# Feed-forward of a Trainium2 kernel: gate and up from seven block products, down in groups of two chunks

## The edit

The two halves of D and the two halves of the tokens make blocks, and gate and up of one chunk are the two halves of a 2 x 2 block product. The change computes it from seven products instead of eight (a Winograd form of Strassen's scheme): four sums and differences of weight blocks (GpSimd, per chunk), four of token blocks (VectorE, per expert), seven products of two 128-row steps and three matmuls, 42 per chunk, in a ring of five PSUM banks, and eight copies and sums of the results (one on ScalarE, seven on VectorE). Silu writes a PSUM bank of its own; the transposes of the next expert's tokens move between the products and share the two banks of the down product. The down product is done after chunks 2, 4, 6, 8 and 10, for two chunks at a time (and the eleventh alone), and VectorE adds each group to an accumulator in SBUF that starts as the residual.

```diff
-    NH = N // T
-    R = 3
-    LN_AT = (0, 1, 3, 4)
+    H = C // 2
+    XT = 4
+    RING = 3
+    NF = E * FC
+    PG1X11, PG2X21, PU2T4, PS2T2, PS4X22, PS3T3, PS1T1 = range(7)
+    ORDER = (PG1X11, PG2X21, PS2T2, PS3T3, PU2T4, PS1T1, PS4X22)
+    BANKS = 5
+    AFTER = {2: ((0, 1),), 4: ((2, 3),), 6: ((4, 5),), 8: ((6, 7),), 10: ((8, 9), (10,))}
+    TURNS = {2: (0, 1), 3: (2, 3), 6: (4, 5), 7: (6, 7)}
+    GROUPS = [g for f in range(FC) for g in AFTER.get(f, ())]
+    NG = len(GROUPS)
...
-        w13_in = sb("w13_in", [P, 2, 2, C, P])
-        w13_hi = sb("w13_hi", [P, R, 2, C, P], F32R)
-        w13_lo = sb("w13_lo", [P, R, 2, C, P], F32R)
+        w13_in = sb("w13_in", [P, 2, 4, H, P])
+        w13_hi = sb("w13_hi", [P, 2, 7, H, P], F32R)
+        w13_lo = sb("w13_lo", [P, 2, 7, H, P], F32R)
...
+        xf = sb("xf", [P, 7, H, T])
+        x_hi = sb("x_hi", [P, 7, H, T], F32R)
+        x_lo = sb("x_lo", [P, 7, H, T], F32R)
+        first = sb("first", [P, T])
+        base = sb("base", [P, T])
+        both = sb("both", [P, T])
...
-        hid = sb("hid", [P, FC, N])
-        gate_ps = [psum(f"gate_ps{n}", [P, T]) for n in range(2)]
-        up_ps = [psum(f"up_ps{n}", [P, T]) for n in range(2)]
-        turn_ps = [psum(f"turn_ps{n}", [P, C, P]) for n in range(2)]
+        hid = sb("hid", [P, 2, 2, T])
+        acc = sb("acc", [P, NT, D])
+        prod_ps = [psum(f"prod_ps{n}", [P, T]) for n in range(BANKS)]
+        silu_ps = psum("silu_ps", [P, T])
...
+        def bank(k, j):
+            return prod_ps[(7 * k + ORDER.index(j)) % BANKS]
...
+        LOW_DVE = ORDER[:4]
+        LOW_POOL = ORDER[4:]
...
+            def weights_low(k):
+                if not exists(k):
+                    return
+                w, hi, lo = w13_in[:, k % 2], w13_hi[:, k % 2], w13_lo[:, k % 2]
+                pool.wait_ge(g_high, k + 1)
+                g_.tensor_tensor(lo[:, 0:2], w[:, 0:2], hi[:, 0:2].bitcast(F32), ALU.subtract).then_inc(g_low, 1)
+                pool.wait_ge(u_high, k + 1)
+                g_.tensor_tensor(lo[:, 2], w[:, 3], hi[:, 2].bitcast(F32), ALU.subtract).then_inc(u_low, 1)
+                pool.wait_ge(u_low, k + 1)
+                pool.wait_ge(g_low, k + 1)
+                g_.tensor_tensor(w[:, 3], w[:, 2], w[:, 3], ALU.add).then_inc(s1_made, 1)
+                pool.wait_ge(s1_made, k + 1)
+                g_.tensor_tensor(w[:, 2], w[:, 0], w[:, 2], ALU.subtract).then_inc(s34_made, 1)
+                pool.wait_ge(s34_made, 2 * k + 1)
+                g_.tensor_tensor(w[:, 0], w[:, 3], w[:, 0], ALU.subtract).then_inc(s2_made, 1)
+                pool.wait_ge(s2_made, k + 1)
+                g_.tensor_tensor(w[:, 1], w[:, 1], w[:, 0], ALU.subtract).then_inc(s34_made, 1)
+                pool.wait_ge(s_high, k + 1)
+                g_.tensor_tensor(lo[:, 3:7], w[:], hi[:, 3:7].bitcast(F32), ALU.subtract).then_inc(s_low, 1)
...
+                    weights_low(k + 1)
+                    low_w2(k)
+                    if f == FC - 1 and e + 1 < E:
+                        for j in LOW_POOL:
+                            tokens_low(e + 1, j)
...
+            def multiply(k, j):
+                e, f = divmod(k, FC)
+                if f == 0:
+                    if j in LOW_DVE:
+                        pe.wait_ge(x_low_dve, len(LOW_DVE) * e + LOW_DVE.index(j) + 1)
+                    else:
+                        pe.wait_ge(x_low_pool, len(LOW_POOL) * e + LOW_POOL.index(j) + 1)
+                if j in (PG1X11, PG2X21):
+                    pe.wait_ge(g_low, k + 1)
+                elif j == PU2T4:
+                    pe.wait_ge(u_low, k + 1)
+                else:
+                    pe.wait_ge(s_low, k + 1)
+                n = 7 * k + ORDER.index(j) - BANKS
+                if n >= 0:
+                    k0, j0 = n // 7, ORDER[n % 7]
+                    if j0 == PS1T1:
+                        pe.wait_ge(up2_made, k0 + 1)
+                    pe.wait_ge({PG1X11: first_copied, PG2X21: gate1_made, PS2T2: base_made, PS3T3: both_made,
+                                PU2T4: up1_made, PS1T1: gate2_begun, PS4X22: gate2_made}[j0], k0 + 1)
+                for c in range(H):
+                    hi, lo = w13_hi[:, k % 2, j, c], w13_lo[:, k % 2, j, c]
+                    pe.matmul(bank(k, j)[:], hi, x_hi[:, j, c], start=(c == 0), stop=False)
+                    pe.matmul(bank(k, j)[:], hi, x_lo[:, j, c], start=False, stop=False)
+                    mm = pe.matmul(bank(k, j)[:], lo, x_hi[:, j, c], start=False, stop=(c == H - 1))
+                mm.then_inc(product, 1)
...
+            def down(e, g):
+                group = GROUPS[g]
+                for n in range(NT):
+                    t = (NG * e + g) * NT + n
+                    if t >= 2:
+                        pe.wait_ge(down_added, t - 1)
+                    if n < 2:
+                        pe.wait_ge(xf_made, turns_before(e, g))
+                    for f in group:
+                        k = e * FC + f
+                        if n in (0, NT // 2):
+                            pe.wait_ge(hid_low1 if n == 0 else hid_low2, k + 1)
...
+                        pe.matmul(down_ps[n % 2][:], hi, w2_hi[:, k % RING, :], start=(f == group[0]), stop=False)
+                        pe.matmul(down_ps[n % 2][:], hi, w2_lo[:, k % RING, :], start=False, stop=False)
+                        mm = pe.matmul(down_ps[n % 2][:], lo, w2_hi[:, k % RING, :], start=False, stop=(f == group[-1]))
+                    mm.then_inc(down_summed, 1)
...
+                    for j in ORDER:
+                        multiply(k, j)
+                        if e + 1 < E and j == PS3T3:
+                            for n in TURNS.get(f, ()):
+                                turn(e + 1, n)
+                    for group in AFTER.get(f, ()):
+                        down(e, GROUPS.index(group))
...
+            def high_g(k):
+                if not exists(k):
+                    return
+                act.wait_ge(w13_loaded[k % 2], 32 * (k // 2 + 1))
+                if k >= 2:
+                    act.wait_ge(product, summed(k - 2, PG2X21))
+                f_(w13_hi[:, k % 2, 0:2], w13_in[:, k % 2, 0:2], ACT.Copy).then_inc(g_high, 1)
...
+            def high_s(k):
+                if not exists(k):
+                    return
+                act.wait_ge(s34_made, 2 * k + 2)
+                if k >= 2:
+                    act.wait_ge(product, summed(k - 2, PS4X22))
+                f_(w13_hi[:, k % 2, 3:7], w13_in[:, k % 2], ACT.Copy).then_inc(s_high, 1)
...
+            def copy_first(k):
+                act.wait_ge(product, summed(k, PG1X11))
+                if k > 0:
+                    act.wait_ge(gate1_made, k)
+                    act.wait_ge(base_made, k)
+                f_(first[:], bank(k, PG1X11)[:], ACT.Copy).then_inc(first_copied, 1)
...
+                    copy_first(k)
+                    high_g(k + 1)
+                    high_u(k + 1)
+                    silu1(k)
+                    high_s(k + 1)
+                    if more:
+                        for n in TURNS.get(f, ()):
+                            copy_turned(e + 1, n)
+                    if more and f == FC - 1:
+                        tokens_high(e + 1, ORDER[0])
+                        tokens_high(e + 1, ORDER[1])
+                    hidden_high(k, 0)
+                    silu2(k)
+                    high_w2(k)
+                    hidden_high(k, 1)
+                    if more and f in (1, 5):
+                        x_rstd(e + 1, (1, 5).index(f))
+                    if more and f == FC - 1:
+                        for j in ORDER[2:]:
+                            tokens_high(e + 1, j)
...
+            def t1(e):
+                dve.wait_ge(xf_made, (e + 1) * NT)
+                v.tensor_tensor(xf[:, PS1T1], xf[:, PS3T3], xf[:, PG1X11], ALU.subtract).then_inc(t1_made, 1)
...
+                v.tensor_tensor(xf[:, PS2T2], xf[:, PS4X22], xf[:, PS1T1], ALU.subtract).then_inc(t2_made, 1)
+                v.tensor_tensor(xf[:, PS3T3], xf[:, PS4X22], xf[:, PS3T3], ALU.subtract).then_inc(t3_made, 1)
+                v.tensor_tensor(xf[:, PU2T4], xf[:, PG2X21], xf[:, PS2T2], ALU.subtract).then_inc(t4_made, 1)
...
+            def gate1(k):
+                dve.wait_ge(first_copied, k + 1)
+                dve.wait_ge(product, summed(k, PG2X21))
+                if k > 0:
+                    dve.wait_ge(silu1_made, k)
+                v.tensor_tensor(gated[:, 0], bank(k, PG2X21)[:], first[:], ALU.add).then_inc(gate1_made, 1)
...
+                v.tensor_tensor(base[:], bank(k, PS2T2)[:], first[:], ALU.add).then_inc(base_made, 1)
+                v.tensor_tensor(both[:], bank(k, PS3T3)[:], base[:], ALU.add).then_inc(both_made, 1)
+                v.tensor_tensor(hid[:, k % 2, 0], bank(k, PU2T4)[:], both[:], ALU.add).then_inc(up1_made, 1)
+                v.tensor_tensor(hid[:, k % 2, 1], bank(k, PS1T1)[:], both[:], ALU.add).then_inc(up2_made, 1)
```

(278 more changed lines are left out.)

296 lines of the change are left out of this document (109 added, 187 removed).

## The computation

```python
def _L0_ffn_ref(inputs, w1, w3, w2):        # B 4, T 2048, D 512
    E = w1.shape[0]                          # 8
    C = T // E                               # 256
    x = inputs.reshape(B, E, C, D)
    gate = jnp.einsum('becd,edf->becf', x, w1)
    up = jnp.einsum('becd,edf->becf', x, w3)
    h = jax.nn.silu(gate) * up
    out = jnp.einsum('becf,efd->becd', h, w2)
    return out.reshape(B, T, D)

x = L0_attn_x
x = x + _L0_attn_ref(_layernorm(x), ...)
x = x + _L0_ffn_ref(_layernorm(x), w1, w3, w2)
```

## Baseline

| | us |
|---|---|
| time, median of 3 runs (lowest, highest) | 2577.9 (2575.59, 2580.75) |
| the profiled execution's own time | 2582.0 |
| its span in the profile | 2580.3 |
| PE (TensorE matmul) busy | 2334.0 (90%) |
| PEld (TensorE weight load) busy | 1852.5 (72%) |
| DVE (VectorE) busy | 1294.4 (50%) |
| ACT (ScalarE) busy | 1119.8 (43%) |
| POOL (GpSimd) busy | 807.2 (31%) |

### Its profile

One profiled execution on the slowest core, in us unless ns is written; L12 is line 12 of the kernel. 1 busy time (PEld: TensorE's weight loads), 2 busy tenths in 40 slices (PEclk: granted clock), 3 DMA queues, 4 the chain that ended last, 5 costly groups with the idle time before them and its releaser, 6 DMA issues.

```text
span 2580.3 us, 28379 instructions
## 1 busy us (share of the span) xinstructions
PE 2334.0 (90%) x9936; PEld 1852.5 (72%) x9936; DVE 1294.4 (50%) x1725; ACT 1119.8 (43%) x1763; POOL 807.2 (31%) x599
## 2 busy tenths in 40 slices
PE   4776888888888886699999999999999999999999
PEld 3555666666666664488888888888888888888887
DVE  6989999999999982313313214214115115115112
ACT  5766777777777763223223223223223223123221
POOL 3334445445445542232032131131131231230220
PEclk9888899999999998899999999999999999999999
DMA  3010111111111112322222223222223232223211
GB/s 98 17 33 17 39 52 53 49 50 50 54 54 62 38 53 95 118 89 79 77 90 82 67 85 90 66 82 94 70 74 92 68 90 82 80 72 92 64 54 58
DMA packets 166325, 175.96 MB, mean 68 GB/s; under 512 B 13616, under 2 KB 103728, under 8 KB 166192
## 3 DMA queue, kind: packets, MB, share of 16 engines
q1 hardware_dynamic: 166192, 174.12, 21.8%
HBM read 140.52 MB, written 33.55 MB: 67 GB/s over the span
## 4 chain that ended last, share of the span: by engine, by line
PE 58%; DVE 0%; DMA 0%; ACT 0%; issue 0%; SPq 0%; ACTq 0%
PE gate_ps L1176 6%; PE gate_ps L1178 6%; PE gate_ps L1177 6%; PE up_ps L1176 6%; PE up_ps L1178 6%; PE up_ps L1177 6%; PE down_ps L1205 6%; PE down_ps L1207 6%; PE down_ps L1206 6%; PE turn_ps L1169 1%; DMA xt<-x 0%; DVE xT_lo L1329 0%; DVE xt L1322 0%; ACT xT_hi L1252 0%; DVE bn L1312 0%
## 5 line engine op out<-in xcount | busy, mean ns | idle before, releaser
L1139 POOL TENSOR_TENSOR w_lo<-w_in,w_hi 128x512 fp32r<-128x512 f32 x176 | 223.2, 1290 | 1105.4 <-ACT w_hi L1235 1105.4
L1339 DVE TENSOR_TENSOR hid<-up_ps,gated 128x512 f32<-128x512 f32 x176 | 121.7, 692 | 825.4 <-PE up_ps L1178 824.1
L248 POOL TENSOR_TENSOR mix_lo<-mixed,mix_hi 128x512 fp32r<-128x512 f32 x192 | 301.9, 1587 | 393.6 <-ACT mix_hi L450 393.6
L319 PE MATMUL acc_ps<-mix_hi,w_hi 128*128 128x512 f32 x768 | 325.5, 424 | 100.8 <-DVE G L724 48.9
L1257 ACT ACTIVATE gated<-gate_ps 128x512 f32<-128x512 f32 x176 | 105.1, 597 | 668.7 <-PE gate_ps L1178 668.6
L320 PE MATMUL acc_ps<-mix_lo,w_hi 128*128 128x512 f32 x768 | 313.5, 408 | 0.0
L321 PE MATMUL acc_ps<-mix_hi,w_lo 128*128 128x512 f32 x768 | 313.5, 408 | 0.0
L1176 PE MATMUL gate_ps<-xT_hi,w_hi 128*128 128x512 f32 x704 | 279.3, 397 | 2.8 <-DVE xT_lo L1329 2.8
L1205 PE MATMUL down_ps<-w_hi,hid_hi 128*128 128x512 f32 x704 | 280.1, 398 | 0.0
L1178 PE MATMUL gate_ps<-xT_hi,w_lo 128*128 128x512 f32 x704 | 278.9, 396 | 0.0
L1177 PE MATMUL gate_ps<-xT_lo,w_hi 128*128 128x512 f32 x704 | 278.9, 396 | 0.0
(11 more groups left out here) (116 smaller groups left out, 4068.8 us busy)
## 6 DMA issues: line engine op xcount, KB each, us to landing
w_in<-w SPq DMA_DIRECT2D x264, 256.0 KB, 3.4
xres<-x SPq DMA_DIRECT2D x128, 256.0 KB, 2.9
xin<-x SPq DMA_DIRECT2D x64, 256.0 KB, 2.8
x<-xout SPq DMA_DIRECT2D x64, 256.0 KB, 2.0
xt<-x SPq DMA_DIRECT2D x32, 512.0 KB, 4.2
out<-xout SPq DMA_DIRECT2D x64, 256.0 KB, 3.2
rw<-wT_k SPq DMA_DIRECT2D x1, 1024.0 KB, 5.7
rw<-wT_v SPq DMA_DIRECT2D x1, 1024.0 KB, 7.8
```

The lines of the kernel that those rows point to most:

```text
L248: g_.tensor_tensor(mix_lo[:, c, :], mixed[:, chunk(kind, s, c) % RING, :], mix_hi[:, c, :].bitcast(F32), ALU.subtract).then_inc(lo_made, 1)
L319: pe.matmul(acc_ps[:, g, :], hi, mix_hi[:, c, :], start=(c == 0), stop=False)
L1139: g_.tensor_tensor(w13_lo[:, f % R, n], w13_in[:, f % 2, n], w13_hi[:, f % R, n].bitcast(F32), ALU.subtract).then_inc(w13_low, 1)
```

## On the chip

New time over old: 1.0674, so slower.

The changed kernel takes 2753.8 us (median; 2746.7 to 2754.0), the kernel before 2578.4: ratio 1.0674, 95% interval 1.0654 to 1.0694. Slower by 175 us, where 58 us less was forecast. The code of the mixing stage is the same and the feed-forward layer starts at nearly the same time in both traces (1059 and 1058 us), so the difference lies in the feed-forward layer.

The account below looks back on a forecast made before the run. The prediction took TensorE to bound the kernel in the feed-forward layer. Its terms, -122 + 34 + 16 + 8 + 6 = -58 us, gave 2520 us, range 2470 to 2575.

Parts of the forecast that it names:

- The saving: Feed-forward layer, TensorE: 6 of 48 matmuls fewer in each of 88 chunks, 528 x 0.2315 = 122 us less.
- the term for the down groups: Each down group's third tile waits for VectorE, which first finishes the chunk: 40 x 0.4 = 16 us more.
- the one-chunk last group: Last down group of each expert, holding one chunk: 1 us per expert, 8 us more.
- The GpSimd chain: Weight sums in chunks with no down group behind them: TensorE waits 0.7 us each, 48 x 0.7 = 34 us.
- The rival in the forecast: Sharing lengthens GpSimd's chain: 48 chunks each wait 2.8 us, 134 us, giving about 2620 us; chance of slower 0.12.
- The start: Before the layer's first product, all eight tiles and four token sums come first: about 6 us more net.
- The transposes: Transposes on TensorE in the feed-forward layer keep their number; no time was added for them.

## Afterwards

### Why the prediction was wrong

**The main cause.** TensorE waits at each of the five down groups of an expert (the down product of the two or three newest chunks), 2.6 to 6.8 us each (1.8 to 3.8 in the last expert), 158 us in all, and behind most of these waits it runs some eight matmuls at 1.2 instead of 2.4 GHz. The third down tile cannot start before VectorE has added the first one, and VectorE's in-order queue has other chunk-end work first; at chunks 2, 6 and 10 ScalarE's queue is in the way too. Shown: with the two queues reordered and nothing else changed, the kernel took 2594.2 us, 160 of the 175 us back. And the work in those queues is late because of GpSimd: with its weight operations cut to 8 elements in the unchanged order (nearly all low parts and sums of the weights left out) the kernel took 2568.7 us. Together the two gave 2535.2 us, so they are largely two handles on the same waits, not two losses to be added.

**The saving.** The forecast took 528 matmuls at 0.2315 us, 122 us, off the path. That stands: with both queues reordered and GpSimd's operations cut, TensorE was busy without a gap from 1680 to 1710 us and did 131 matmuls in these 30 us, 0.229 us each. But it shows only in part even there: 2535.2 us are 43 us less than the kernel before, not 122.

**The step that failed** is the term for the down groups: 40 of them (five per expert) were to cost 0.4 us each, 16 us, and the one-chunk last group 8 us more. It was sized as if VectorE began its four chunk-end operations of 0.7 us on time and at their usual length. Measured were 158 us of waits there in the matmul rows (198 in the weight-load rows, which begin to wait sooner). Three things were missing from the term: the low half of hid (the hidden values that the down product takes) at 1.39 us on average instead of 0.7, because it stands still until the GpSimd operation that is running when it starts has ended; ScalarE's copies of the transposed tiles, queued behind a split that waits for GpSimd; and the end of the expert, where ScalarE splits tokens of the next expert before it makes the high half that VectorE needs (VectorE stands 2.6 us for it), a token split of 2.2 us and a second low half stand in front of the additions too, and the wait is 6.7 us.

**The clock was left out.** No term said what TensorE does after a wait. The same 2112 down matmuls show 75 us more (906.9 us against 831.7). At half clock one shows 0.63 instead of 0.39 us and starts 0.43 instead of 0.23 us after the one before, so by estimate this is about 75 x 0.20 / 0.24 = 63 us.

**The GpSimd chain.** The forecast gave it 34 us of TensorE waiting for the weight sums, 0.7 us in each of 48 chunks; 22 us were measured, in 16 waits, about two per expert. The size was fair and the place wrong: the chain did its harm through ScalarE, which waited 398 us for it and held up everything queued behind, and through VectorE. GpSimd's operations of a chunk took 9.5 us (the sum of their mean lengths), where the forecast had 8.4. With the chain shortened to 8-element operations and GpSimd kept as busy as before by work that nobody waits for, the kernel took 2627.5 us, 126 us less. The rival in the forecast (2620 us, slower) had the right engine, but expected its waits at the products, not at the down groups.

**The start.** The first product starts 30.5 us after the first load, before 14.7; the kernel before then paused its products 5 us for its second half of tokens. About 11 us more, not 6.

**The transposes** were put at nothing, since their number stays. TensorE waited 30.5 us for the normalised tokens that they turn, 17.9 of them at the start of the layer (counted there); the other 13 us are waits between the products, where the kernel before had none.

The sum with measured terms and the estimate for the clock: -122 + 11 + 158 to 198 (down groups) + 22 (weight sums) + 13 (transposes) + 63 (clock) = 145 to 185 us; measured 175.

### What to carry to other kernels

When TensorE's work is cut, list for each PSUM bank what must happen before it is free, and walk that list through the in-order queues of the engines that do it: the price is the whole stretch of queue in front of the releasing operation, not the operation. In groups with only two banks, put the additions that free banks ahead of work that nobody waits for yet; and try reordering at two engines together, since one wait can hide the next: here reordering ScalarE's queue alone gained nothing (2759.5 us), reordering VectorE's alone 101 us, and both together 160. Price a wait of TensorE as idle time and look whether slow matmuls follow it: here they cost an estimated 63 us beside 158 us of waits.

### What the runs showed of the hardware

In the changed kernel a VectorE operation with both inputs in SBUF (128x512, float32) took 0.68 or 0.69 us in the 17 cases in which no GpSimd operation was running when it began. In the other 159 it ended 0.53 to 0.57 us after that GpSimd operation had ended, whatever its own length (0.74 to 2.45 us), so it stood still rather than ran slowly; the mean of all was 1389 ns. With GpSimd's weight operations cut to 8 elements the mean was 731 ns. An operation of the same size with one input in PSUM took 0.68 or 0.69 us in all 176 cases beside the same GpSimd work. The Trainium skill gives a rule for this in "SBUF — State Buffer", section "Who interferes with whom": a VectorE instruction with two SBUF inputs contends with a GpSimd instruction that reads SBUF, and the order of issue decides which one blocks. The 159 and the 176 cases agree with it.

A pause of TensorE of 2.67 us was followed by a granted clock of 0.51 for about 3 us. Slow matmuls of this kind stood behind 35 of the 40 waits at down groups and cost an estimated 63 us in all (from 75 us more in the down matmuls' rows), beside the 158 us of the waits.
